# A routed feed-forward layer: the down projection in three f16 products of value and remainder, with VectorE's tile operations reordered

**Trace summary.** How to read it: one execution, slowest core, us unless ns; L and a number is a source line. 1 busy time by engine, 2 the same in 40 slices (tenths; PEclk the granted TensorE clock), 3 DMA queues, 4 the chain that set the end, 5 groups by cost and what they waited for, 6 DMA issues and landing times.

```text
span 402.0 us, 14400 instructions
## 1 busy us (share of the span) xinstructions
PE 323.1 (80%) x4552; PEld 261.3 (65%) x4553; DVE 247.6 (62%) x865; ACT 229.5 (57%) x676; POOL 235.4 (59%) x462
## 2 busy tenths in 40 slices
PE   1167698898898989898989888685399998999991
PEld 0055577777686868686877776573177676767771
DVE  5336447878898989898989897894123332333320
ACT  1045477977888888878788865454033233333330
POOL 7053748767888888888888876552024333423342
PEclk9998969989999999999999989769599999999996
DMA  2761995452353534343434320001211211111100
GB/s 71 160 206 24 284 270 119 98 118 70 77 124 78 123 77 113 84 104 93 104 93 100 95 69 16 16 22 58 55 42 54 56 48 37 53 52 51 55 14 0
DMA packets 85968, 34.00 MB, mean 85 GB/s; under 512 B 70125, under 2 KB 81943, under 8 KB 85926
## 3 DMA queue, kind: packets, MB, share of 16 engines
q1 hardware_dynamic: 83046, 28.84, 28.9%
q0 software_dynamic: 2304, 4.33, 3.2%
q10 hardware_dynamic: 576, 0.28, 0.2%
HBM read 28.48 MB, written 5.48 MB: 84 GB/s over the span
## 4 chain that ended last, share of the span: by engine, by line
PE 33%; issue 21%; POOL 19%; DVE 10%; SPq 5%; DMA 5%; ACT 3%; POOLq 1%; ACTq 1%; DVEq 0%
PE bank L1225 11%; POOL routed_rows L440 4%; PE score_ps L1212 3%; PE score_ps L1207 3%; POOL bias_m L462 3%; POOL row L411 3%; POOL rstd L411 3%; DMA bias_in<-in_fside_Bx16xSxS_dram 2%; PE score_ps L1214 2%; PE score_ps L1213 2%; POOL shift L414 2%; PE bank L1223 2%; DMA halfmask<-in_fside_SxS_dram 2%; PE scoreT_ps L1059 2%; POOL shift L409 1%
## 5 line engine op out<-in xcount | busy, mean ns | idle before, releaser
L492 POOL DMA_INDIRECT out_dram<-ffn_tiles,tile_in x40 | 38.8, 970 | 81.4 <-DVE ffn_tiles L952 81.0
L462 POOL TENSOR_TENSOR bias_m<-bias_in,halfmask 128x1024 f32<-128x1024 f32 x32 | 75.4, 2356 | 2.5 <-DMA bias_in<-in_fside_Bx16xSxS_dram 2.5
L944 DVE TENSOR_TENSOR ffn_tiles<-bank,ffn_tiles 128x128 f16<-128x128 f32 x40 | 11.7, 292 | 70.0 <-ACT ffn_tiles L638 70.0
L1059 PE MATMUL scoreT_ps<-ident,score 128*128 128x128 f32 x256 | 52.0, 296 | 0.5 <-issue 0.4
L1061 PE MATMUL scoreT_ps<-maxT,pick 128*128 128x128 bf16 x256 | 49.7, 230 | 0.0
L440 POOL DMA_INDIRECT routed_rows<-row_out,dest x32 | 34.0, 1061 | 22.3 <-issue 17.5
L1225 PE MATMUL bank<-w2T,ffn_tiles 128*128 x320 | 46.3, 288 | 0.0
L645 ACT ACTIVATE ffn_tiles<-score_ps 128x512 f32<-128x512 f32 x40 | 23.9, 597 | 37.1 <-PE score_ps L1214 37.1
L758 DVE SCALAR_TENSOR_TENSOR score<-bias_m,score_ps 128x1024 f32<-128x1024 f32 x32 | 39.1, 1221 | 7.3 <-POOL bias_m L462 4.8
L1059 PEld LDWEIGHTS scoreT_ps<-ident,score 128*128 128x128 f32 x256 | 38.8, 152 | 5.3 <-issue 0.9
L1225 PEld LDWEIGHTS bank<-w2T,ffn_tiles 128*128 128x128 f32 x320 | 38.7, 191 | 2.6
(11 more groups left out here) (205 smaller groups left out, 925.2 us busy)
## 6 DMA issues: line engine op xcount, KB each, us to landing
bias_in<-in_fside_Bx16xSxS_dram SPq DMA_DIRECT2D x64, 256.0 KB
tile_in<-routed_rows SPq DMA_DIRECT2D x40, 68.0 KB, 1.8
ctx_in<-in_ctx_dram SPq DMA_DIRECT2D x32, 64.0 KB, 3.0
w2raw<-in_L_ffn_W_dram SPq DMA_DIRECT2D x1, 2048.0 KB, 15.4
out_dram<-ffn_tiles,tile_in POOLq DMA_INDIRECT x40, 2.2
routed_rows<-row_out,dest POOLq DMA_INDIRECT x32, 2.4
routed_rows<-filler SPq DMA_DIRECT2D x5, 68.0 KB, 1.6
routed_rows<-filler ACTq DMA_DIRECT2D x4, 68.0 KB, 1.6
```

Of the source, the lines that this page charges most:

```text
L462: nc.gpsimd.tensor_tensor(bias_m[:, b], bias_in[:, b], halfmask[:, :].rearrange("p (a s) -> p a s", a=1).to_broadcast([P, H, T]), ALU.add) ...
L492: nc.gpsimd.indirect_dma_start(out=out_rows, out_offset=bass.IndirectOffsetOnAxis(ap=tile_in[:, buf, W_ID:W_ID + 1].bitcast(U32), axis=0), ...
L1059: mm(o, score[:, b, 2 * r:2 * r + 2, :].rearrange("p h s -> p (h s)"), ident[:], is_transpose=True, start=True, stop=False, skip_group_che ...
```

**Starting point.**

| what | value |
|---|---|
| median of 3 runs | 429.69 us (429.85, 409.21, 429.69) |
| the profiled execution | 403.75 us, span 402.0 us |
| mean granted TensorE clock | 0.937 |
| busy over the span: PE, DVE, ACT, POOL | 323.1, 247.6, 229.5, 235.4 us |
| window 326 to 346 us: PE, DVE, ACT, POOL busy | 18.81, 6.12, 6.63, 6.94 us |
| tile loads begin | 285.15 us |
| first and last transpose of a tile | 287.37, 387.31 us |

**Reference program.**

```python
def _L0_ffn_ref(x, Wr, br, W1, b1, W2, b2):
    D_MODEL, D_FF, N_EXP = (128, 512, 8)
    xf = x.reshape(-1, D)                      # 4096 tokens of 128
    logits = xf @ Wr.T + br
    expert_idx = jnp.argmax(logits, axis=-1)
    h = jax.nn.relu(jnp.einsum('td,efd->etf', xf, W1) + b1[:, None, :])
    y = jnp.einsum('etf,edf->etd', h, W2) + b2[:, None, :]
    out = y[expert_idx, jnp.arange(xf.shape[0])]
    return out.reshape(B, S, D)

x = x + jnp.tanh(g_xattn[0]) * _L0_xattn_ref(_layernorm(x, axis=-1), ctx_1024, ctx_1024, ...)
x = x + jnp.tanh(g_ffn[0]) * _L0_ffn_ref(_layernorm(x, axis=-1), L0_ffn_Wr, ...)
```

**Change tried.** w2 is kept as an f16 value and an f16 remainder, as w1 is. Relu writes the f16 value of the hidden tile, VectorE writes its remainder from the same PSUM tile, and the down projection is value by value, value by remainder of the weight and remainder by value of the weight. What waited for Relu's end waits for the remainder's end. VectorE's list of stages for each step is hidden remainder, normalise, finish, token remainder; it was token remainder, finish, normalise.

```diff
--- before.py
+++ after.py
@@ -128,7 +128,8 @@
         w2raw = sb("w2raw", [P, NE * FC, P])
         w1hi = sb("w1hi", [P, NE * F], F16)
         w1lo = sb("w1lo", [P, NE * F], F16)
-        w2T = sb("w2T", [P, NE * F])
+        w2hi = sb("w2hi", [P, NE * F], F16)
+        w2lo = sb("w2lo", [P, NE * F], F16)
 
 
         x_all = sb("x_all", [P, NP, E])
@@ -197,7 +198,7 @@
         pack = sb("pack", [P, NT // TB])
         tile_in = sb("tile_in", [P, TB, ROW_W])
         free = sb("ffn_tiles", [P, 6 * F + 4 * E])
-        hid = free[:, 0:4 * F].rearrange("p (b c t) -> p b c t", b=4, c=FC)
+        hid = free[:, 0:4 * F].bitcast(F16).rearrange("p (b a c t) -> p b a c t", b=4, a=2, c=FC)
         final = free[:, 4 * F:4 * F + TB * E].rearrange("p (b e) -> p b e", b=TB)
         norm = free[:, 6 * F:6 * F + 2 * E].rearrange("p (b e) -> p b e", b=2)
         tokT = free[:, 6 * F + 2 * E:6 * F + 4 * E].bitcast(F16).rearrange("p (b a t) -> p b a t", b=2, a=2)
@@ -619,7 +620,7 @@
 
                 for w in weights_of(n):
                     act.wait_ge(s("ewT_done"), w + 1)
-                    dst, cols = (w1hi if w < NE else w2T), slice((w % NE) * F, (w % NE + 1) * F)
+                    dst, cols = (w1hi if w < NE else w2hi), slice((w % NE) * F, (w % NE + 1) * F)
                     nc.scalar.copy(dst[:, cols], hid_ps[:, w % 2]).then_inc(s("ew_hi"), 1)
 
             run_steps(act, work)
@@ -642,7 +643,7 @@
                 k, par = TB * turn + buf, buf % 2
                 wait(act, "hid_done", k + 1)
                 wait(act, "ffn_done", k - 3)
-                nc.scalar.activation(hid[:, buf % 4].rearrange("p c t -> p (c t)"), hid_ps[:, par], ACT.Relu
+                nc.scalar.activation(hid[:, buf % 4, 0].rearrange("p c t -> p (c t)"), hid_ps[:, par], ACT.Relu
                                      ).then_inc(s("hid_set"), 1)
 
             run_tiles(act, ((halves, 3, False), (hidden, 2, False)))
@@ -917,11 +918,11 @@
                     plan_tiles()
 
                 for w in weights_of(n):
-                    if w < NE:
-                        dve.wait_ge(s("ew_hi"), w + 1)
-                        cols = slice(w * F, (w + 1) * F)
-                        v.tensor_tensor(w1lo[:, cols], hid_ps[:, w % 2], w1hi[:, cols], ALU.subtract
-                                        ).then_inc(s("ew_lo"), 1)
+                    dve.wait_ge(s("ew_hi"), w + 1)
+                    cols = slice((w % NE) * F, (w % NE + 1) * F)
+                    lo, hi = (w1lo, w1hi) if w < NE else (w2lo, w2hi)
+                    v.tensor_tensor(lo[:, cols], hid_ps[:, w % 2], hi[:, cols], ALU.subtract
+                                    ).then_inc(s("ew_lo"), 1)
 
             run_steps(dve, work)
 
@@ -943,6 +944,14 @@
                 wait(dve, "tok_hi", k + 1)
                 v.tensor_tensor(tokT[:, par, 1], tile_ps[par][:, 0:P], tokT[:, par, 0], ALU.subtract
                                 ).then_inc(s("tok_lo"), 1)
+
+            def hidden_lows(turn, buf):
+
+                k, par = TB * turn + buf, buf % 2
+                wait(dve, "hid_set", k + 1)
+                v.scalar_tensor_tensor(out=hid[:, buf % 4, 1].rearrange("p c t -> p (c t)"), in0=hid_ps[:, par],
+                                       scalar=0.0, in1=hid[:, buf % 4, 0].rearrange("p c t -> p (c t)"),
+                                       op0=ALU.max, op1=ALU.subtract).then_inc(s("hid_lo"), 1)
 
             def finish(turn, buf):
 
@@ -953,7 +962,7 @@
                                        in1=tile_in[:, buf, W_X:W_X + E], op0=ALU.mult, op1=ALU.add
                                        ).then_inc(s(f"final{buf}"), 1)
 
-            run_tiles(dve, ((token_lows, 3, False), (finish, 0, False), (normalise, 4, False)))
+            run_tiles(dve, ((hidden_lows, 1, False), (normalise, 4, False), (finish, 0, False), (token_lows, 3, False)))
 
         @block.tensor
         def _(pe):
@@ -1168,7 +1177,7 @@
                     if w >= 2:
 
                         pe.wait_ge(s("ew_hi"), w - 1)
-                        pe.wait_ge(s("ew_lo"), min(w - 1, NE))
+                        pe.wait_ge(s("ew_lo"), w - 1)
                     for c in range(FC):
                         last = tr(hid_ps[:, w % 2, c * P:(c + 1) * P], (w1raw if w < NE else w2raw)[:, (w % NE) * FC + c, :],
                                   ident[:])
@@ -1185,7 +1194,7 @@
             pe.wait_ge(s("b1_set"), 3)
             pe.wait_ge(s("b2_set"), 3)
             pe.wait_ge(s("ew_hi"), 2 * NE)
-            pe.wait_ge(s("ew_lo"), NE)
+            pe.wait_ge(s("ew_lo"), 2 * NE)
 
             def experts(turn):
                 k1 = slice(turn, turn + 1) if isinstance(turn, int) else bass.ds(turn, 1)
@@ -1203,7 +1212,7 @@
 
                 k, par = TB * turn + buf, buf % 2
                 wait(pe, "tok_lo", k + 1)
-                wait(pe, "hid_set", k - 1)
+                wait(pe, "hid_lo", k - 1)
                 mm(hid_ps[:, par], b1hl[:, bass.ds(e * P, P)], b1pick[:].rearrange("p c t -> p (c t)"),
                    start=True, stop=False, skip_group_check=True)
                 for c in range(FC):
@@ -1217,12 +1226,15 @@
             def down(turn, buf, e):
 
                 k, par = TB * turn + buf, buf % 2
-                wait(pe, "hid_set", k + 1)
+                wait(pe, "hid_lo", k + 1)
                 wait(pe, f"final{(buf - 2) % TB}", turn + (buf > 1))
                 o = out_ps[par][:, 0:E]
                 mm(o, ones16[:], b2hl[:, bass.ds(e * E, E)], start=True, stop=False)
                 for c in range(FC):
-                    last = mm(o, hid[:, buf % 4, c], w2T[:, bass.ds(e * F + c * P, P)], start=False, stop=(c == FC - 1))
+                    w = bass.ds(e * F + c * P, P)
+                    mm(o, hid[:, buf % 4, 0, c], w2hi[:, w], start=False, stop=False)
+                    mm(o, hid[:, buf % 4, 0, c], w2lo[:, w], start=False, stop=False)
+                    last = mm(o, hid[:, buf % 4, 1, c], w2hi[:, w], start=False, stop=(c == FC - 1))
                 last.then_inc(s("ffn_done"), 1)
 
             run_tiles(pe, ((load, 3, False), (up, 2, True), (down, 1, True)), experts)
```

**Predicted.** TensorE was taken to set the pace of the tile stage: -10.5 us in the tiles, + 0.4 for filling and draining, + 4 ahead of them, about -6 us (1.5%), giving 423.5 us, range 399 to 428.

**Effect.** New time over old: 1.0459, so slower.

The changed kernel takes 424.36 us (median of 10 runs, 422.88 to 441.39). The kernel before, run again beside it, takes 408.85 us (median of 10, 403.32 to 429.85), so the median of 429.69 that stood ahead of the prediction was of too few runs. The ratio is 1.0459, with a 95% interval of 1.0405 to 1.0513: the change costs 4.6%. Some executions of both kernels take about 15 us more than the others at a lower granted clock, and the ratio is of the shorter ones alone.

The account below looks back on a forecast made before the run.

Parts of the forecast that it names:

- The count of products: Down projection of a tile: twelve f16 products replace eight f32 ones, 0.77 us at the up projection's pace, 0.23 less.
- the term of 10.5 us gained in the tiles: Tile stage: 0.23 to 0.3 us less a tile, over 40 tiles 9 to 12 us, say 10.5.
- The path stays on TensorE: Tile stage: the remainder ends about 1.5 us after the up projection's last product, its products start about 2.1 after.
- The cost ahead of the tiles: Weight stage: eight new subtractions of 0.69 us between the w2T copies make the last copy some 4 us later.
- The new operation: VectorE in each tile: one added operation of 128x512, 0.69 us, making its tile 1.66 us, under the new 2.2.
- The rival that the prediction feared: Tile stage: VectorE's new order holds up a tile, 2.5 us each, about 436 us; slower by over 2%: 0.07.
- The level: Whole kernel: likeliest median 423.5 us, going by the upper of earlier runs near 409 and near 430.

**Why the prediction was wrong.**

The prediction was 1.5% faster (about 6 us less), and the kernel became 4.6% slower, 1.0459 (1.0405 to 1.0513).

**The main cause** is the work of TensorE's sequencer on addresses, which the prediction left out. The expert of a tile is known at run time only, so each chunk of weights needs an address that the sequencer computes in line with the matmuls it issues. Splitting w2 into two tensors doubled these operations in the down projection, from 160 to 320 over the 40 tiles, while the products got faster. The step from tile to tile rose from 2.45 to 2.76 us and the tile stage from 100.6 to 114.9 us. With the addresses of the down projection fixed (every tile reads one expert's w2), and all products, waits and VectorE work kept, the step was 2.15 us and the stage 89.4 us. With only those of the remainder of w2 fixed, four operations a tile fewer, the kernel took 408.13 us in place of 424.36. Whether it is the number of these operations that counts, or that they stand between the products, the runs do not tell.

**The count of products was right, and was not the limit.** The prediction took the twelve f16 products as 0.77 us at the pace of the up projection, against 1.00 for the f32 ones, and a tile as about 2.2 us. The run with fixed addresses has just that array: 2.15 us. But in the changed kernel the same twelve take 1.00 us (342.60 to 343.60), since two address operations stand in every chunk (two matmul operands at run-time addresses, three products), and a chunk comes round every 0.225 us. In the kernel before, the f32 passes were slow enough (0.11 us each) for the sequencer to work ahead. With its down addresses fixed, that kernel kept its step of 2.45 us. So the slow passes hid the sequencer, and the gain of 0.3 us on the array turned into a wait for issue. The step that failed is the term of 10.5 us gained in the tiles: it took the twelve products at the array's pace and had nothing for the sequencer. The tile stage became 14.3 us longer. "The path stays on TensorE" held for the engine only: it moved from the array to the sequencer.

The Trainium skill, Perfetto Trace Analysis, section Sequencer Loop, says that a sequencer pushes engine instructions into a queue and starts control instructions in its own microcode. By that rule address operations delay the array only once the queue has run dry, and the two traces agree: four address operations stood 0.2 to 0.6 us ahead of the first down product before, and between the products after. The same page warns that the matmul row's busy time is a bad measure of how near a kernel is to its limit. The traces agree with that too: in the tile stage PE was busy 97.7 of 101 us before and 104.7 of 115 after, while with fixed addresses the same products needed 89.4 in all.

**The ends of turns were not in the sum.** There the sequencer branches and loads two words of experts. Before, the branch (333.77) and the first load (334.16) ran while the array was still at its f32 passes, until 335.04, and the pause on TensorE was 0.77 us. After, the branch starts at 346.26, 0.06 us behind the start of the last product, and the pause is 1.88 us. The steps across the four ends grew from 13.1 to 17.9 us together, 4.9 us of the 14.3.

**The clock took a share.** In the tile stage the records have the half level, 1.2 GHz, for 3.8 us before and 16.6 us after: longer at the start, and 3.4 us at a time after three of the pauses. Mean granted clock of the stage: 0.98 and 0.93. That the pauses bring it about is not shown: no run changes the clock alone.

**The cost ahead of the tiles was sized rightly; the clock came on top.** The prediction had 4 us for eight more subtractions of 0.69 us between the copies and the transposes. From the first transpose of w2 to the start of its last copy it was 6.1 us before, at a granted clock of 1.00, and 11.4 after, at 0.61. With these subtractions alone added to the kernel before it was 11.0, at 0.73. Two runs have this stretch at half clock: the kernel before with only VectorE's order changed took 8.5 us for it, and the changed kernel with fixed addresses in the down projection, which has the subtractions, 12.0. So they cost 3.5 us there. With them and two products in place of three the stretch took 10.6 us at 0.84, so nearer to full clock they cost 4.5 at most. The rest of the 5.2 us is the lower clock, which the prediction did not have. The tiles start 6.0 us later; the other 0.8 us lie outside this stretch.

**VectorE was costed rightly.** The new operation takes 0.69 us as predicted. The rival that the prediction feared, that the new order or the wait for the remainder holds a tile up, is ruled out: with every wait and all of VectorE's work kept, fixed addresses alone brought the step from 2.76 to 2.15 us. With the order alone the kernel took 405.83 us beside 405.96. And without the third product and the down projection's wait for the remainder the step at full clock was still 2.65 us. That rival gave 436 us, on the side of the outcome, by a mechanism that isn't there.

**The level was a chance hit.** The predicted level of 423.5 us lies near the measured 424.36 only because it started from a median of 429.69 for the kernel before. With more runs that is 408.85, so an estimate of 6 us less should have read 403.

**What to carry to other kernels.**

Where matmul operands are addressed by a register, count the sequencer's operations a step beside the matmuls, and look whether they stand ahead of the products or between them: if the products get faster, the sequencer is what is left. Two tensors that are always read at the same index cost two address operations. A busy array in the profile does not show this; idle time put down to "issue" at the ends of loops, products that start further apart than their like nearby, and a step that varies from tile to tile do. And four f32 products replaced by twelve f16 ones save 0.32 us of 1.00 on the array here (0.68 with nothing in the way), which is worth nothing unless what feeds the array keeps up. When the length of a stretch is compared between two runs, look at the granted clock of both first: in the weight stage here the clock alone made 8.5 us of 6.1.

**What the runs showed of the hardware.**

- A register operation on TensorE's sequencer reads 32 to 46 ns in its record, but costs much more in place: two of them in a chunk with three products made that chunk 0.225 us long where the three products alone take 0.17. Without the eight of the down projection a tile is 0.61 us shorter, 0.08 us each, and then the array limits.
- The run with less work had the lower clock. With four of the 24 f16 products of a tile gone, the granted clock of the tile stage was 0.73 (0.93 with them). From 352 to 372 us of that trace PE was busy for 20.00 us by its records, and the granted clock was 0.51, nearly all of it the level of 1.2 GHz.
- The stretch in which TensorE transposes w2 and ScalarE copies it out, with nothing added, took 6.1 us at a granted clock of 1.00 and 8.5 us at 0.52.
